# The shared expert moved into the router's stage, and the last stage moved into the experts' block with sixteen row buffers

### What is the reference?

```python
router_logits = x @ gate_w.T
probs = softmax(router_logits)
topk_w, topk_idx = top_k(probs, 6)
topk_w = topk_w / sum(topk_w)
combine = sum(one_hot(topk_idx, 64) * topk_w[..., None], axis=1)
h = silu(einsum('th,eih->tei', x, experts_w1))        # experts_w1 (64, 176, 256)
y = einsum('tei,ehi->teh', h, experts_w2)
routed_out = einsum('teh,te->th', y, combine)
g, u = split(x @ shared_gate_up.T)                    # two halves of 352
shared_out = silu(g) * u @ shared_down.T
x = layernorm(x + routed_out + shared_out)
```

### Which lines change?

The shared expert's weights are loaded at the start of `route`. TensorE computes twelve units (four chunks of 512 tokens by three tiles of the hidden width, gate and up), five of them ahead of the prefix sums, two behind the count, five ahead of the one-hot products; ScalarE applies Silu to the gate and copies the up product out of its bank, and GpSimd multiplies the two. The down products are accumulated on TensorE together with `x`, which enters through a product with the identity; three come ahead of the one-hot products, ten between them (one for eight pairs), three behind. ScalarE copies each sum back to `x`. The stage `combine` is gone: in the experts' block SyncE waits for the last scatters and then issues sixteen loads of 768 KB, one to a buffer each, into the memory of `tiles` and `sums`, which the experts no longer use. VectorE adds the six weighted rows of a tile, measures it at once, and scales in groups of 4, 4, 4, 3 and 1 tiles; each group is stored as it is done. `rows` gets nine buffers instead of eight.

```diff
@@
 HPAD = 96
 SHARED = 2 * WIDE
 SH_TILES = (128, 128, 96)
+ST = len(SH_TILES)
 
 FULL = TOK * TOP // P
 STEPS = FULL + EXPERTS - 1
 TILES = STEPS + 1
 RING = 70
+NORM = ((0, 4), (4, 8), (8, 12), (12, 15), (15, 16))
 Y_ROWS = TOP * TOK
 assert sum(SH_TILES) == SHARED
 
@@
         past = sb("past", [P, 2, EXPERTS - 1])
         owner_f, owner_i = sb("owner_f", [P, 2, 2]), sb("owner_i", [P, 2, 2], I32)
         tile_f = sb("tile_f", [P, 2])
+        w_up = sb("w_up", [P, KT, 2 * SHARED])
+        w_down = sb("w_down", [P, ST, E])
+        sh_gate = [sb(f"sh_gate{i}", [P, CH]) for i in range(2)]
+        sh_up = [sb(f"sh_up{i}", [P, CH]) for i in range(2)]
+        sh_h = [sb(f"sh_h{i}", [P, ST, CH]) for i in range(NCH)]
+        g_ps, u_ps = ps("g"), ps("u")
+        s_ps = [ps("s"), g_ps, u_ps]
+        sh_in, gated, upped, silu, u_in, fuse, sh_made, sh_kept = (sem(n) for n in (
+            "sh_in", "gated", "upped", "silu", "u_in", "fuse", "sh_made", "sh_kept"))
+        UNITS = NCH * ST
         l_ps = [ps(f"l{i}") for i in range(2)]
         m_ps = ps("m")
         t_ps = ps("t")
@@
         @block.sync
         def _(sp):
             sp.dma_start(w_r[:], a["w_router"].rearrange("(k p) n -> p k n", p=P)).then_inc(w_r_in, 16)
+            sp.dma_start(w_up[:], a["w_sh_up"].rearrange("(k p) n -> p k n", p=P)).then_inc(sh_in, 16)
+            for m, width in enumerate(SH_TILES):
+                sp.dma_start(w_down[0:width, m], a["w_sh_down"][m * P:m * P + width]).then_inc(sh_in, 16)
             sp.dma_start(a["x_rows"].rearrange("(t p) n -> p t n", p=P), x[:]).then_inc(x_out, 16)
             sp.wait_ge(owned, 1)
             sp.dma_start(a["owners"].rearrange("(j p a) -> p j a", p=P, j=2), owner_i[:]).then_inc(owner_out, 16)
@@
             ordered(pool.affine_select(out=below[:, 1], in_=below[:, 1], compare_op=ALU.is_ge, fill=0.0,
                                        base=0, pattern=[[1, EXPERTS]], channel_multiplier=-1))
             ordered(pool.memset(sums[:, 0], 0.0))
+            for n in range(UNITS):
+                width = SH_TILES[n % ST]
+                pool.wait_ge(silu, n + 1)
+                pool.wait_ge(u_in, n + 1)
+                pool.tensor_tensor(sh_h[n // ST][0:width, n % ST], sh_gate[n % 2][0:width], sh_up[n % 2][0:width],
+                                   ALU.mult).then_inc(fuse, 1)
             pool.wait_ge(split, 1)
             for n, (t, k) in list(enumerate(pairs))[1::2]:
                 if n >= HOTS:
@@
 
         @block.tensor
         def _(pe):
+            def shared_up(n):
+                width, at = SH_TILES[n % ST], slice(n // ST * CH, (n // ST + 1) * CH)
+                for j, (bank, free, done) in enumerate(((g_ps, silu, gated), (u_ps, u_in, upped))):
+                    if n:
+                        pe.wait_ge(free, n)
+                    for k in range(KT):
+                        col = j * SHARED + n % ST * P
+                        mm = pe.matmul(bank[0:width, :], w_up[:, k, col:col + width], x_t[:, k, at],
+                                       start=(k == 0), stop=(k == KT - 1))
+                    mm.then_inc(done, 1)
+
+            def shared_down(t):
+                if t >= 3:
+                    pe.wait_ge(sh_kept, t - 2)
+                pe.wait_ge(u_in, UNITS)
+                pe.wait_ge(fuse, (t // TC + 1) * ST)
+                out = s_ps[t % 3][:, 0:E]
+                pe.matmul(out, ident[:], x[:, t], start=True, stop=False)
+                for m, width in enumerate(SH_TILES):
+                    mm = pe.matmul(out, sh_h[t // TC][0:width, m, t % TC * P:(t % TC + 1) * P], w_down[0:width, m],
+                                   start=False, stop=(m == ST - 1))
+                mm.then_inc(sh_made, 1)
+
             pe.wait_ge(w_r_in, 16)
             for t in range(NT):
                 for k in range(KT):
@@
                                    x_t[:, k, t * P:(t + 1) * P], w_r[:, k], start=(k == 0), stop=(k == KT - 1))
                 mm.then_inc(lg_made, 1)
 
-
+            pe.wait_ge(sh_in, 16 * (1 + ST))
+            for n in range(5):
+                shared_up(n)
             pe.wait_ge(consts, 14)
             pe.wait_ge(vc, A_VC)
             pe.wait_ge(lg_in, 2)
@@
             pe.wait_ge(vc, A_VC + 1)
             pe.matmul(t_ps[:, 0:2 * EXPERTS], count[:], below[:].rearrange("p a e -> p (a e)"),
                       start=True, stop=True).then_inc(based, 1)
+            shared_up(5)
+            shared_up(6)
             pe.matmul(m_ps[:, 0:(TOP - 1) * FULL], zeros[:, 0:P], zeros[:], start=True, stop=False)
             pe.wait_ge(spread_in, 1)
             pe.matmul(b_ps[:, 0:2 * TILES], ones_f[:], spread[:].rearrange("p a q -> p (a q)"),
                       start=True, stop=True).then_inc(bounded, 1)
+            for n in range(7, UNITS):
+                shared_up(n)
+            for n in range(3):
+                shared_down(n)
 
             for n, (t, k) in enumerate(pairs):
+                if n >= HOTS and n % 8 == 0:
+                    shared_down(n // 8 + 1)
                 pe.wait_ge(hot_in, n + 1)
                 if n % 2:
                     pe.wait_ge(hot_low_in, n // 2 + 1)
                 place_in = m_ps[:, k * FULL:(k + 1) * FULL] if k < TOP - 1 else t_ps[:, 2 * P:2 * P + FULL]
                 pe.matmul(place_in, hot_low[:, n % HOTS], hot_high[:, n % HOTS],
                           start=(t == 0 and k == TOP - 1), stop=(t == NT - 1 and k >= TOP - 2)).then_inc(hot_used, 1)
+            for t in range(len(pairs) // 8 + 1, NT):
+                shared_down(t)
 
         @block.scalar
         def _(act):
@@
 
             act.wait_ge(vc, 3)
             act.activation(expo[:], expo[:], ACT.Exp).then_inc(exp_in, 1)
+            for n in range(UNITS):
+                width = SH_TILES[n % ST]
+                act.wait_ge(gated, n + 1)
+                if n >= 2:
+                    act.wait_ge(fuse, n - 1)
+                act.activation(sh_gate[n % 2][0:width], g_ps[0:width, :], ACT.Silu).then_inc(silu, 1)
+                act.wait_ge(upped, n + 1)
+                act.activation(sh_up[n % 2][0:width], u_ps[0:width, :], ACT.Copy).then_inc(u_in, 1)
+            act.wait_ge(x_out, 16)
+            for t in range(NT):
+                act.wait_ge(sh_made, t + 1)
+                act.activation(x[:, t], s_ps[t % 3][:, 0:E], ACT.Copy).then_inc(sh_kept, 1)
 
         @block.vector
         def _(dve):
@@
     with ExitStack() as ctx:
         sb, ps, sem = scope(nc, ctx, "exp")
         tok_i, dst_i, mask, owner, ident = (keep[n] for n in ("tok_i", "dst_i", "mask", "owner", "ident"))
-        B, RB, YB, XB, LEAD = 5, 8, 8, 2, 6
+        x, x_t, weight = keep["x"], keep["x_t"], keep["weight"]
+        B, RB, YB, XB, LEAD = 5, 9, 8, 2, 6
         w1 = [sb(f"w1_{i}", [P, KT, 2, HALF]) for i in range(B)]
         w2 = [sb(f"w2_{i}", [HPAD, 2, E]) for i in range(B)]
-        rows = [sb(f"rows{i}", [P, E]) for i in range(RB)]
+        rows_all = sb("rows", [P, RB * E])
+        rows = [rows_all[:, i * E:(i + 1) * E] for i in range(RB)]
         tiles = sb("tiles", [P, RING, KT, P])
         xt = [sb(f"xt{i}", [P, 1, KT, P]) for i in range(XB)]
         ht = [sb(f"ht{i}", [HPAD, 2, P]) for i in range(2)]
         sums = sb("sums", [P, RING, E])
+        LOW = RING // TOP
+        flat = tiles[:].rearrange("p r k n -> p (r k n)")
+        got = [(flat[:, t * TOP * E:(t + 1) * TOP * E] if t < LOW else
+                sums[:].rearrange("p r n -> p (r n)")[:, (t - LOW) * TOP * E:(t - LOW + 1) * TOP * E]
+                ).rearrange("p (k n) -> p k n", k=TOP) for t in range(NT)]
         cleared = sem("cleared")
         xt_ps = [ps(f"xt_ps{i}") for i in range(2)]
         h_ps = [ps(f"h_ps{i}") for i in range(2)]
         y_ps = [ps(f"y_ps{i}") for i in range(2)]
+        norm = norm_parts((sb, ps, lambda n: sem("ln_" + n)), keep, turn=False)
+        added, stored = sem("added"), sem("stored")
+        got_in = [sem(f"got_in{t}") for t in range(NT)]
         w_in = [sem(f"w_in{i}") for i in range(B)]
         rows_in = [sem(f"rows_in{i}") for i in range(RB)]
         y_out = [sem(f"y_out{i}") for i in range(YB)]
@@
                 sp.dma_start(w2[n][0:HALF], a["w2"][e].rearrange("p (j n) -> p j n", j=2)).then_inc(w_in[n], 16)
             for n in range(B):
                 sp.wait_ge(w_in[n], 32 * len(range(n, STEPS, B)))
+            sp.wait_ge(xt_in, STEPS)
+            for n in range(YB):
+                sp.wait_ge(y_out[n], 16 * len(range(n, FULL, YB)))
+            for t in range(NT):
+                sp.dma_start(got[t], a["y_rows"].rearrange("(k t p) n -> t p k n", k=TOP, p=P)[t]).then_inc(got_in[t], 16)
+            for a0, a1 in NORM:
+                sp.wait_ge(norm["normed"], a1)
+                sp.dma_start(a["out"].rearrange("(t p) n -> p t n", p=P)[:, a0:a1], x[:, a0:a1]).then_inc(stored, 16)
+            sp.wait_ge(stored, 16 * len(NORM))
 
         @block.gpsimd
         def _(pool):
```

(57 more changed lines are left out.)

### What does the profiler show before the change?

The page is one execution under the profiler, slowest core; times in us unless marked ns, Lnnn a source line. Parts: engine busy times, 40 slices in busy tenths (PEclk is TensorE's granted clock), DMA queues, the critical chain, the costliest instruction groups (busy, mean ns, idle before and its releaser), DMA issues. The chain is left out here.

```text
span 1390.5 us, 20781 instructions
## 1 busy us (share of the span) xinstructions
PE 1121.5 (81%) x6175; PEld 648.9 (47%) x6214; DVE 860.6 (62%) x1630; ACT 592.2 (43%) x1210; POOL 572.3 (41%) x569
## 2 busy tenths in 40 slices
PE   5499989999999858998889541679999899995673
PEld 2252222222222234556546440258888788872342
DVE  6499999999999456645555648933333222221756
ACT  1127767777777825551235110045555444430000
POOL 6000645766445636773220110854445755550000
PEclk9789999999999979999999755579999999997876
DMA  4970514422400040000000010078888778876511
GB/s 132 190 165 9 87 20 51 60 36 33 57 9 15 10 159 1 1 1 0 1 1 1 1 63 0 1 198 238 241 231 244 239 241 258 261 236 218 156 38 45
DMA packets 128365, 137.17 MB, mean 99 GB/s; under 512 B 47414, under 2 KB 99350, under 8 KB 128191
## 3 DMA queue, kind: packets, MB, share of 16 engines
q1 hardware_dynamic: 118767, 110.42, 32.1%
q0 software_dynamic: 9216, 25.18, 5.8%
q10 hardware_dynamic: 272, 0.26, 0.1%
HBM read 109.06 MB, written 24.12 MB: 96 GB/s over the span
## 5 line engine op out<-in xcount | busy, mean ns | idle before, releaser
L495 ACT ACTIVATE l_ret_store<-attn_st 128x512 f32<-128x512 f32 x512 | 280.1, 598 | 105.5 <-PE attn_st L406 89.0
L519 DVE TENSOR_REDUCE attn_neg<-attn_mx 128x8 f32<-128x1024 f32 x256 | 299.5, 1202 | 14.9 <-PE attn_mx L386 13.8
L1861 DVE SCALAR_TENSOR_TENSOR exp_sums<-exp_y_ps,moe_mask,exp_sums 128x256 f32 x159 | 76.9, 484 | 210.2 <-PE exp_y_ps L1795 100.2
L1786 PE MATMUL exp_h_ps<-exp_xt,exp_w 128*88 128x128 f32 x1272 | 173.7, 281 | 7.3 <-DMA exp_w<-in_w 6.3
L386 PE MATMUL attn_mx<-attn_k_st,attn_q_st 96*128 96x512 bf16 x512 | 156.3, 387 | 16.9 <-DVE attn_neg L519 14.2
L1795 PE MATMUL exp_y_ps<-exp_w,exp_ht 96*128 96x256 f32 x636 | 165.9, 384 | 0.0
L406 PE MATMUL attn_st<-attn_q_st,attn_k_st 128*128 128x512 bf16 x473 | 160.5, 384 | 6.3 <-DMA attn_q_st<-attn_neg_rows 3.2
L1786 PEld LDWEIGHTS exp_h_ps<-exp_xt,exp_w 128*88 128x88 f32 x1272 | 149.3, 160 | 27.9 <-DMA exp_w<-in_w 24.0
L418 PE MATMUL attn_o<-l_ret_store,l_ret_tab 128*32 128x512 f32 x1024 | 136.4, 605 | 2.8 <-ACT l_ret_store L495 0.8
L1750 POOL DMA_INDIRECT y_rows<-exp_sums,moe_dst_i x96 | 93.9, 978 | 80.7 <-DVE exp_sums L1861 73.7
L1745 POOL DMA_INDIRECT exp_rows<-x_rows,moe_tok_i x96 | 91.7, 955 | 83.3 <-PE exp_xt_ps L1775 67.3
(11 more groups left out here) (275 smaller groups left out, 1797.6 us busy)
## 6 DMA issues: line engine op xcount, KB each, us to landing
exp_w<-in_w SPq DMA_DIRECT2D x318, 176.0 KB
comb_got<-y_rows SPq DMA_DIRECT2D x16, 768.0 KB, 6.7
parts<-l0b_front SPq DMA_DIRECT2D x32, 192.0 KB, 9.6
attn_k_st<-parts SPq DMA_DIRECT2D x48, 128.0 KB, 7.2
attn_q_st<-parts SPq DMA_DIRECT2D x48, 128.0 KB, 7.8
l_ret_tab<-in_tables SPq DMA_DIRECT2D x4, 1024.0 KB, 10.5
keep_x_t<-in_x_t SPq DMA_DIRECT2D x4, 512.0 KB
keep_x<-in_x SPq DMA_DIRECT2D x1, 2048.0 KB, 14.0
```

Source lines behind the costliest of these rows:

```text
L495: act.activation(probs[s % 2][:, h], st_ps[n % BANKS][:], ACT.Exp, scale=SCALE0).then_inc(exp_done, 1)
L519: dve.tensor_reduce(neg[m % 2][:, i], mx_ps[slot["score", n] % 2][:].rearrange("p (j k) -> p j k", k=P), AX.X, ALU.max, negate=True).then_ ...
L1786: mm = pe.matmul(h_ps[b % 2][0:HALF, j * P:(j + 1) * P], w1[n][:, k, j], xt[b % XB][:, 0, k], start=(k == 0), stop=(k == KT - 1))
L1861: dve.scalar_tensor_tensor(out=sums[:, bass.ds(at, 1)], in0=y_ps[b % 2][:, 0:E].unsqueeze(1), scalar=mask[:, b:b + 1], in1=sums[:, bass.ds ...
```

### What were the times without the change?

| what | value |
|---|---|
| median of 3 runs | 1389.64 us |
| profiled execution, own time | 1392.18 us |
| its span in the trace | 1390.5 us |
| TensorE busy | 1121.5 us (81%) |
| VectorE busy | 860.6 us (62%) |
| ScalarE busy | 592.2 us (43%) |
| GpSimd busy | 572.3 us (41%) |
| first matmul of `route` / first gather of `experts` | 808.98 / 907.87 us |
| last scatter of `experts` / first load of `combine` | 1250.51 / 1261.80 us |
| first fused product of VectorE in `combine` | 1273.55 us |
| first load of `y_rows` issued | 1263.70 us |

### What happened to the run time?

Faster: a run takes 3.3% less time than it did.

| | before | after |
|---|---|---|
| median | 1390.59 us (10 runs, 1386.78 to 1394.57) | 1344.48 us (9 runs, 1340.48 to 1352.52) |
| profiled execution, own time | 1392.18 us | 1342.44 us |
| its span in the trace | 1390.5 us | 1340.7 us |
| first logit matmul to first gather of the experts | 98.9 us | 112.5 us |
| first gather to last scatter | 342.6 us | 341.2 us |

The ratio after to before is 0.967, 95% interval 0.9649 to 0.9691: 46 us faster by the medians. The two spans differ by 49.8 us, 2.3 of which lie ahead of the changed code: the first logit matmul started at 808.98 before and at 806.65 after, and between 808.9 and 812.0 in the experiments, whose code up to there is the same; another 1.4 lie in the experts' stage. So stages are compared by their lengths, not by their positions.

What follows compares the result with a forecast made beforehand. The prediction took VectorE as nearly always the limit at the end. The end's 54 us saved, less 9 us added to the router's stage, gave 45 us net and 1346 us, range 1334 to 1366.

Steps and rivals of the forecast that it cites:

- the end: After the last scatter: VectorE left only sums, statistics and scaling, ending near 1336 instead of 1390.5, 54 us less.
- the router's stage: Between first logit matmul and first gather: shared units and down products moved there lengthen it by about 9 us.
- the close: End of the last stage: root, last scaling and a store of one tile, 5 us.
- a late start of the one-hot rows: Router's stage: GpSimd, which fuses, begins its 31.15 us of one-hot rows near 874.5 instead of 870.75.
- the three down products behind them: End of the router's stage: three down products follow the one-hot loop, within the stage's growth of about 9 us.
- The 1 us for TensorE: Router's stage: five shared units must fit before the prefix sums, ready at 844.4; about 1 us of delay expected.
- The clock risk: One-hot loop: TensorE's clock, granted 0.50 before, was expected to hold high with down products between; otherwise some 35 us more.
- slow case of 35 us: Router's stage without the high clock: five units reach 859, each eight pairs take 5 us rather than 2.6.
- way to a slower kernel: Low clock through the whole router's stage, 50 us more, and late or outrun y_rows loads: 1396 us; slower given 0.03.
- the late loads: Last stage: loads of y_rows that VectorE outruns or that start late, taking the rest of the gain.

### Why was the prediction right, and where its terms were off?

The main cause of the measured gain: the shared expert is no longer computed in the last stage, where VectorE had to wait for TensorE's products. The kernel before with only that arithmetic left out of its last stage, with nothing merged and no buffer added, took 1341.65 us instead of 1390.3: 48.7 us less, which is more than the whole change brought (46 us, 1344.48); by its trace 14 of them are VectorE's own work on the shared expert and 34 its idle time. From the kernel before to the kernel after, VectorE's idle time between the first load of `y_rows` and the last scaling went from 51.1 to 9.0 us, and its work from 71.7 to 60.6.

The forecast, 1346 us, was 1.5 us off, and that this is so little is luck: it had the end 5.6 us too long and the router's stage 4.6 us too short, and the two errors cancel.

**The end was forecast 54 us shorter, and was 59.6 us shorter** (from the last scatter to the end of the span, 140.0 to 80.4 us). The mechanism was right: VectorE does sums, statistics and scaling without a stop. Three sizes were off. The forecast had the sums begin 9.5 us after the last scatter was issued; the first load was issued after 2.5 us, its data came 4.8 us later, and the sums began after 7.3 us. A tile took 3.65 us, not 4.06: the sums followed each other at 0.52 us where the old stage had them at 0.56, and the statistics took 0.53, not 0.7; sixteen tiles make 6.6 us of that. Against that stands the close: root, last scaling and store were put at 5 us, and from the last scaling alone to the end of the span it took 8.3 us.

**The router's stage was forecast 9 us longer, and was 13.6 us longer.** This was the step that failed, and it failed in its reason too. The forecast had 3.7 us for a late start of the one-hot rows, nothing for the rows themselves, and the rest, some 5 us, for the three down products behind them; the trace has 8.3 us up to the start of VectorE's rows, 3.6 for the rows and 1.7 behind them. The forecast looked for the delay in TensorE's order: five units ahead of the prefix sums, about 1 us late. In the trace TensorE stood ready 2.9 us ahead of the prefix sums. What was late was VectorE, whose sort ran beside GpSimd's twelve products: six comparisons took 7.97 instead of 6.90 us, a copy 1.38 instead of 0.43, five additions 4.54 instead of 3.60, 16 dependent sums 5.48 instead of 3.59, three of six multiplications 0.6 to 0.9 more each, and a cast 1.14 instead of 0.21: 8.3 us in all. With the GpSimd product left out, and every matmul and ScalarE pass in place, all of them fell back to their old times, and the kernel took 1336.72 us, 7.8 less. What the products cost VectorE beside them stood in the forecast at nothing. The 1 us for TensorE was right in itself: without the products TensorE made the chain 0.7 us longer. But it was hidden behind the larger delay. The other 5 us, behind the start of the rows, stayed when the products were left out; they went when the whole shared expert was left out of the stage (99.0 us from the first logit matmul to the first gather, 98.9 before). How they divide between TensorE's work and ScalarE's copies was not tried.

The Trainium skill, "SBUF — State Buffer", section "Who interferes with whom", has the rule for this: VectorE and GpSimd share a pair of ports as an exclusive lock, and a VectorE instruction with two inputs in SBUF, or a copy or cast in a two-port mode, blocks against a GpSimd instruction that reads SBUF, while a reduction does not. By that rule the trace agrees in what was hit: the cast of 0.21 us that met a product ended 0.07 us after it, the two-input multiplications that began beside a product grew, and the reductions stayed at 1.22 us, beside a product too. The meetings cost VectorE 0.6 to 1.1 us each, where a product took 1.26 us or more.

**The clock risk did not come.** In the one-hot loop TensorE was granted 0.50, the lower level (1.2 GHz), before, with 7.7 of 10 us busy; with the down products between the one-hot products it was granted 1.00 (2.4 GHz), with 25.9 of 28 us busy, after an unbroken run of shared units. The forecast's slow case of 35 us hung on this. Two of the forecast's figures don't fit what they stand beside: 35 us more would have given 1381 us, outside its range to 1366; and its way to a slower kernel, 1396 us, is 1346 and the 50 us for the clock alone, which leaves nothing for the late loads that it names beside them.

**What the other parts of the change are worth.** Putting the last stage into a block of its own again gave 1349.53 us, 5.1 more. That is within what the medians leave open, but the traces show its parts: 8.9 us more between the last scatter and the first load, and 4.8 less at the end of the kernel. With eight row buffers instead of sixteen the kernel took 1343.11 us, no difference: loads ran at 348 GB/s, that is 2.3 us for the 786,432 bytes of a tile, and VectorE needs 3.65. Leaving the whole shared expert out of the router's stage gave 1333.87 us, so its new place costs 10.6 us by the medians (13.5 in the stage by the traces).

The account of the end goes by the traces, from the last scatter to the end of the span. It took 140.0 us before and 91.5 with the shared expert's arithmetic left out: 48.5 us. With the last stage in a block of its own, but the shared expert's weights loaded in the router's stage and each tile measured at once, it took 84.7, another 6.8 less: 1.8 ahead of the first load of `y_rows`, 2.9 between it and the first sum (no weights' loads stand ahead of it any more), 1.6 from the first sum to the last scaling, where sums 0.04 us closer outweigh the dearer statistics, and 0.4 behind it. These parts were changed together and not tried one by one. The merge takes it to 80.4. Of these 59.6 us the router's stage takes 13.6 back; the 1.4 us of the experts and the 2.3 ahead of the changed code make up the rest of the 49.8 us between the two spans (46 by the medians).

### What carries over to other kernels?

Work of another engine that stands between a consumer's own steps can cost far more than its busy time: 12 fused products and 16 additions were 14.6 us of VectorE's work and cost 49 us, since each group waited for TensorE. Move such work to where its producer is idle, and then ask for each engine in the new place what runs beside it; an idle GpSimd isn't free beside a VectorE chain, and it was the GpSimd product that set the larger part of the price there, 8.0 of 13.6 us. Count buffers by the consumer's pace: where a load took 2.3 us and its consumer 3.65, eight were as good as sixteen.

### What did the runs show that was not expected?

- The time for a change of block vanished only in part: 11.4 us between the last scatter and the first load with a block of its own, 2.5 merged, but 8.3 instead of 3.5 us from the last scaling to the end of the kernel. Neither 24 semaphores more (8.5 us) nor 8 less (8.3 us) changed it; its cause is open.
- The same weighted sum took 0.52 us from start to start with one wait in front of it and 0.56 us with two, in the kernel before and in the one without the shared expert alike. That the second wait is the reason was not tried.
- GpSimd's own product was stretched too where it met VectorE: 1.8 to 1.9 us for three of the twelve, 1.26 to 1.36 for the others.
